# Rows of x and of the output moved by indirect DMAs from GpSimd instead of plain DMAs

### Which function is being tuned?

```python
def reference(x, ctx_768, mask, ...):
    x = x + _L0_xattn_ref(_layernorm(x), ctx_768, ...)        # 16 heads of 16, clip, softmax
    x = x + _L0_ffn_ref(_layernorm(x), w_gate, w_up, w_down)  # 4-bit weights, 16-bit activations
    x = x + _L1_xattn_ref(_layernorm(x), ctx_768, mask, ...)  # 16 heads of 64, a null key, norms
    x = x + _L1_ffn_ref(_layernorm(x), W, b, Wg, bg)          # 8 experts, the top 2 weighted
    return x
```

### What does the change do?

Batches 2 and 3 of x no longer come by two plain DMAs from SyncE: GpSimd issues 16 indirect gathers of one tile, one in each step of tiles 0 to 15. The row numbers come from an iota, so each gather reads the same rows that the plain load read. Each of the 32 output tiles leaves by an indirect scatter from GpSimd, two steps after its own, instead of 16 plain stores from SyncE. GpSimd's loop over the experts' tiles is unrolled. `rows` is a tile of 128 x 32 uint32, and the three new semaphores are those that the code names.

```diff
@@ -872,8 +876,7 @@
                 pr.load(sp)
                 load_x(0, 2)
                 fw.load(sp, c["w"])
-                for b in range(1, B):
-                    load_x(b)
+                load_x(1)
                 pr.load_masks(sp)
                 pr.store_context(sp)
                 pr.store_masks(sp)
@@ -1079,9 +1082,21 @@
                     if a.ok():
                         rsqrt(a, yve, col(c["hrstd"], a), s_ve2, s_rs2)
 
+                def gather_x(t):
+                    pool.indirect_dma_start(
+                        out=c["xs"][:, t * D:(t + 1) * D], out_offset=None,
+                        in_=c["x"].rearrange("b s d -> (b s) d"),
+                        in_offset=bass.IndirectOffsetOnAxis(ap=c["rows"][:, t:t + 1], axis=0),
+                    ).then_inc(c["s_gather"][t // TPB - 2], 16)
+
                 pr.selectors(pool)
+                pool.iota(c["rows"][:], pattern=[[P, NT]], base=0, channel_multiplier=1).then_inc(c["s_rows"], 1)
                 for t in range(FIRST, LAST + 1):
                     body(At(t))
+                    if 0 <= t < 2 * TPB:
+                        if t == 0:
+                            pool.wait_ge(c["s_rows"], 1)
+                        gather_x(2 * TPB + t)
                     if t in DEQ:
                         fw.dequantise(pool, *DEQ[t])
 
@@ -1133,8 +1148,10 @@
                     if new.ok():
                         if new.t0 == 0:
                             dve.wait_ge(s_x0, 16)
-                        if new.t0 == 2 or new.t0 % TPB == 0 and new.t0 > 0:
+                        if new.t0 == 2 or new.t0 == TPB:
                             dve.wait_ge(s_xin[new.t0 // TPB], 16)
+                        if new.t0 in (2 * TPB, 3 * TPB):
+                            dve.wait_ge(c["s_gather"][new.t0 // TPB - 2], 16 * TPB)
                         dve.bn_stats(stats[:, new.p, :], xt(new)).then_inc(s_stat, 1)
 
                     def statistics_done():
@@ -2613,20 +2630,24 @@
                     pool.wait_ge(s_veps, a.of(lambda n: n + 1))
                     pool.tensor_tensor(rstd[:, a.p:a.p + 1], ve[:, a.p:a.p + 1], c["mhalf"][:],
                                        ALU.pow).then_inc(s_rstd, 1)
-            for t in range(FIRST, LO):
+            def scatter(t):
+                pool.wait_ge(s_done, t + 1)
+                pool.indirect_dma_start(
+                    out=out.rearrange("b s d -> (b s) d"),
+                    out_offset=bass.IndirectOffsetOnAxis(ap=c["rows"][:, t:t + 1], axis=0),
+                    in_=xs[:, t * D:(t + 1) * D], in_offset=None).then_inc(c["s_scat"], 16)
+
+            for t in range(FIRST, LAST + 1):
                 body(At(t))
-                yield
-            pipeline(pool, body, LO, LAST, LO, HI)
+                if 0 <= t - 2 < NT:
+                    scatter(t - 2)
+                if t < LO:
+                    yield
+            scatter(NT - 1)
+            pool.wait_ge(c["s_scat"], 16 * NT)
 
         def sync(sp):
-            TO = TPB // 4
-            with sp.Fori(0, NT // TO) as b:
-                sp.wait_ge(s_done, b * TO + TO)
-                sp.dma_start(out.rearrange("b (h t p) d -> (b h) p t d", p=P, t=TO)[bass.ds(b, 1)]
-                             .rearrange("b p t d -> p (b t) d"),
-                             xs[:, bass.ds(b * (TO * D), TO * D)].rearrange("p (t d) -> p t d", d=D)
-                             ).then_inc(s_out, 16)
-            sp.wait_ge(s_out, 16 * (NT // TO))
+            sp.wait_ge(c["s_scat"], 16 * NT)
 
         def vector(dve):
             def body(t):
```

More of the change, by code:

```diff
@@ L149, in _program @@
     ident = sbuf(stack, "ident", [P, P])
+    rows = sbuf(stack, "rows", [P, NT], mybir.dt.uint32)
+    s_rows = stack.enter_context(nc.semaphore("rows"))
+    s_gather = [stack.enter_context(nc.semaphore(f"gather{i}")) for i in range(2)]
+    s_scat = stack.enter_context(nc.semaphore("scattered"))
     mhalf = sbuf(stack, "mhalf", [P, 1])
@@ L175, in _program @@
     first = attention0(nc, sem, sbuf, xt, col, dict(
-        x=x, xs=xs, ident=ident, mhalf=mhalf, pr=pr, ffnw=ffnw, w=w, hmean=hmean, hrstd=hrstd, hamax=hamax))
+        x=x, xs=xs, rows=rows, s_rows=s_rows, s_gather=s_gather, ident=ident, mhalf=mhalf, pr=pr, ffnw=ffnw, w=w, hmean=hmean, hrstd=hrstd, hamax=hamax))
     att0.close()
@@ L185, in _program @@
                                              fold=fold, mw=mw))
-    experts = moe(nc, sem, att, xs, xt, col, dict(w, ident=ident, mhalf=mhalf, mw=mw), out)
+    experts = moe(nc, sem, att, xs, xt, col, dict(w, ident=ident, mhalf=mhalf, mw=mw, rows=rows, s_scat=s_scat), out)
     finish(nc, down, att, experts)
```

### What did one profiled run look like?

How to read it: one execution, slowest core, us unless ns; L and a number is a source line. 1 busy time by engine, 2 the same in 40 slices (tenths; PEclk the granted TensorE clock), 3 DMA queues, 4 the chain that set the end, 5 groups by cost and what they waited for, 6 DMA issues and landing times.

```text
span 1105.0 us, 21065 instructions
## 1 busy us (share of the span) xinstructions
PE 1033.4 (94%) x6538; PEld 878.6 (80%) x6538; DVE 939.7 (85%) x2538; ACT 697.5 (63%) x1848; POOL 467.2 (42%) x527
## 2 busy tenths in 40 slices
PE   7999999998899989787899999999999899999997
PEld 6877878886687756444799999999999878788886
DVE  6899998887776799888667899999988798888885
ACT  2767777674455889678877677777777523333333
POOL 2345454432000588544001366666565543333443
PEclk9999999999899999789899999999999999999999
DMA  9000000000224486699301411011100000000000
GB/s 286 6 1 2 1 1 1 1 2 7 117 115 152 170 280 239 220 349 347 108 1 53 125 51 48 1 49 49 49 1 1 1 11 19 19 19 19 19 19 29
DMA packets 49783, 82.67 MB, mean 75 GB/s; under 512 B 4359, under 2 KB 35423, under 8 KB 49695
## 3 DMA queue, kind: packets, MB, share of 16 engines
q1 hardware_dynamic: 48319, 80.78, 21.5%
q10 hardware_dynamic: 1376, 0.79, 0.3%
HBM read 45.66 MB, written 35.90 MB: 74 GB/s over the span
## 4 chain that ended last, share of the span: by engine, by line
PE 40%; DVE 7%; issue 2%; ACT 2%; POOL 1%; DMA 1%; DVEq 0%; POOLq 0%; ACTq 0%
PE m_ps L2490 12%; PE a_ps L1297 9%; PE a_ps L1367 9%; PE f_ps L2391 4%; PE a_ps L1316 3%; PE m_ps L2514 1%; DMA k_raw<-vw_scratch 1%; PE a_ps L1346 1%; DVE m_xl L2699 1%; PE m_ps L2538 1%; DVE a_sm L1500 0%; ACT f_oq L2373 0%; DVE a_PTl L1524 0%; DVE a_mx L1516 0%; DVE m_g L2686 0%
## 5 line engine op out<-in xcount | busy, mean ns | idle before, releaser
L1388 ACT ACTIVATE a_U<-a_ps,a_mx 128x80 f32<-128x80 f32 x512 | 125.0, 332 | 23.6 <-DVE a_mx L1516 20.6
L1459 POOL TENSOR_TENSOR a_xrs<-a_xve,mhalf 128x1 f32<-128x1 f32 x32 | 31.5, 985 | 150.0 <-DVE a_xve L1588 150.0
L2606 POOL TENSOR_TENSOR m_half<-m_half 128x512 f32<-128x512 f32 x32 | 41.1, 1283 | 117.1 <-ACT m_half L2566 117.1
L1466 POOL TENSOR_TENSOR a_U<-a_U,a_rc 128x1280 f32<-128x1280 f32 x32 | 74.6, 2333 | 35.5 <-DVE a_rc L1506 35.5
L2573 ACT ACTIVATE m_ex<-m_ls 128x8 f32<-128x8 f32 x32 | 6.7, 209 | 131.1 <-DVE m_ls L2662 131.1
L2490 PE MATMUL m_ps<-m_wh,m_xh 128*128 128x512 f32 x256 | 85.6, 415 | 0.0
L2490 PE MATMUL m_ps<-m_wh,m_xl 128*128 128x512 f32 x256 | 80.0, 393 | 0.0
L2490 PE MATMUL m_ps<-m_wl,m_xh 128*128 128x512 f32 x256 | 79.7, 392 | 0.0
L984 PEld LDWEIGHTS a_ps<-vals,a_PT 128*128 128x128 f32 x640 | 76.4, 192 | 2.0 <-issue 0.4
L1516 DVE TENSOR_REDUCE a_mx<-a_ps 128x4 f32<-128x320 f32 x128 | 60.0, 470 | 19.7 <-PE a_ps L1297 19.6
L1098 DVE TENSOR_SCALAR a_U<-a_ps 128x320 f32<-128x320 f32 x128 | 59.2, 483 | 20.5 <-PE a_ps L891 11.6
(11 more groups left out here) (272 smaller groups left out, 3310.7 us busy)
## 6 DMA issues: line engine op xcount, KB each, us to landing
up_scratch<-f_ub SPq DMA_DIRECT2D x24, 512.0 KB, 3.0
f_ul<-up_scratch SPq DMA_DIRECT2D x24, 512.0 KB, 5.6
key_scratch<-p_keys SPq DMA_DIRECT2D x8, 640.0 KB, 6.8
k_raw<-key_scratch SPq DMA_DIRECT2D x8, 640.0 KB, 5.3
k_raw<-vw_scratch SPq DMA_DIRECT2D x4, 1280.0 KB, 6.0
vw_scratch<-p_vw SPq DMA_DIRECT2D x15, 320.0 KB, 5.8
h_scratch<-f_hh SPq DMA_DIRECT2D x8, 512.0 KB, 2.7
h_scratch<-f_hl SPq DMA_DIRECT2D x8, 512.0 KB, 3.1
```

The lines of the kernel that those rows point to most:

```text
L1388: last = act.activation(U[a.p][:, h * KP:(h + 1) * KP], bank(a, g)[:, (h % 4) * KP:(h % 4 + 1) * KP], ACT.Exp, bias=mx[a.p][:, h:h + 1])
L1466: pool.tensor_tensor(heads(U[a.p]), heads(U[a.p]), rc[a.p][:].unsqueeze(2).broadcast_to([P, H, KP]), ALU.mult).then_inc(s_N, 1)
```

### How long did it take before?

| | |
|---|---|
| time, median of 3 runs | 1111.88 us (1108.73 to 1116.33) |
| profiled execution: its span | 1105.0 us |
| busy: PE / DVE / ACT / POOL | 1033.4 / 939.7 / 697.5 / 467.2 us |
| PE, DVE, ACT, POOL busy between 100 and 200 us (first attention) | 97.66, 92.75, 72.37, 50.78 us |
| PE, DVE, ACT, POOL busy between 900 and 1000 us (experts) | 97.25, 88.33, 32.27, 40.29 us |
| loads of x: 3 of 1024 KB, 1 of 768 KB, 1 of 256 KB | 12.8, 11.2 and 4.4 us to landing |

### What happened to the run time?

Change in run time: +0.74%.

The changed kernel takes 1122.59 us (median of 13 runs, 1120.49 to 1125.98); the kernel before, run beside it, 1116.11 us (13 runs, 1108.73 to 1119.96). The ratio is 1.0074 with a 95% interval of 1.0056 to 1.0092: about 8.3 us slower by the ratio (the two medians lie 6.5 us apart). The median is 0.6 us above the top of the forecast range. The kernel before took 4.2 us longer here than the 1111.88 us that the forecast started from.

What follows compares the result with a forecast made beforehand. VectorE and TensorE were taken as busiest in the first attention, TensorE in the experts, so GpSimd's idle time should absorb 48 issues. 1111.9 + 0 to 4 + 1 to 2 - 0.5 gave about 1114 us, range 1108 to 1122.

Steps and rivals of the forecast that it cites:

- An indirect DMA holds GpSimd 1 to 1.5 us: All 48 gathers and scatters: each issue estimated at 1 to 1.5 us of GpSimd, from its own operations of 0.5 to 1.5.
- The scatters hide in the experts' stage: Experts: GpSimd idles 117.1 us over 32 tiles, 3.7 each, waiting for ScalarE, so 32 scatters cost 0 us.
- "Plus 1 to 2 us" at the end: Kernel's end: the last plain store took 2.8 us; the last scatter also needs GpSimd's work, adding 1 to 2 us.
- The slack in the first attention: First attention, gathers at step ends: 12 of 16 free, four steps with an extra weight operation cost 0 to 4 us in all.
- The loads that leave the start save at most 0.5 us: Kernel's start: the two plain loads of x removed there wait for nothing, so at most 0.5 us is saved.
- The strongest way to a slower time: Gather steps: issues hold GpSimd 3 us or slow VectorE, each of 16 growing about 1 us: 1128 us; 16% over 1% slower.

### Why the prediction missed

The forecast was 1114 us, 1108 to 1122, and a change of less than 1%; measured were 1122.59 us and a ratio of 1.0074 (1.0056 to 1.0092). Of the 8.6 us between the two times 4.2 lie in the starting point: the kernel before was taken at 1111.88 us and measured 1116.11 beside the changed one. The rest is the change itself: 6.5 us by the medians and 8.3 by the ratio, where 2.1 were forecast. (The forecast's terms add up to 0.5 to 5.5 us, with 3.0 in the middle.) The main cause of the loss is the end of the kernel. Three scatters are issued one after another behind the last work, and behind the last of them 3.6 us pass without data moving, where a plain store leaves 0.8. This end was priced at 1 to 2 us more than before and measured 5.1. In a kernel with the scatters alone, plain stores for the last three tiles took the ratio from 1.0049 to 1.0001.

- **An indirect DMA holds GpSimd 1 to 1.5 us: right.** Its rows show 0.96 to 1.23 us, and 0.15 to 0.31 us of issue ahead.
- **The scatters hide in the experts' stage: right.** GpSimd's wait for ScalarE falls from 117.1 to 82.2 us. With only the scatters added, and the last three of them replaced by plain stores, the kernel took 1115.19 us, ratio 1.0001 (0.9977 to 1.0025). One premise was misread: GpSimd is not the least busy engine there. Between 900 and 1000 us ScalarE is busy 32.27 us and GpSimd 40.29. The idle time was still enough.
- **"Plus 1 to 2 us" at the end: this step failed, a term sized too small.** From the start of the last addition to the end of the span 3.2 us passed before and 8.3 after. The forecast looked at one scatter. GpSimd took its instructions in order, so the scatters of tiles 29 and 30 stood behind its half additions of tile 31, though their rows had been complete since 1103.1 and 1108.7 us. The three were issued at 1113.30, 1114.84 and 1116.11 us; an estimate from these rows gives the two in front about 2.1 us of the 5.1. The last one by itself was priced too low as well: after its issue ended 4.5 us passed where the plain store had left 2.2. With the scatters alone the kernel took 1120.12 us, ratio 1.0049 (1.0029 to 1.0070): about 5.5 us, and most of the whole loss. With the last three tiles stored from SyncE the end was 2.9 us long and the ratio 1.0001. No run moved fewer than three, so the split between the series and the last scatter stays an estimate.
- **The slack in the first attention: wrong in part.** A step with a dequantisation of 1.47 us in the gather's place lasted 7.83 us like one without, and 12 gathers were taken to be free for that reason, the other four to cost 0 to 4 us. The first six steps were free. Of the next eleven seven lost 0.3 to 1.3 us each, 5.0 together: tile 0 to tile 31 took 233.8 us instead of 228.7. TensorE waited three times behind a gather and a dequantisation in series, as the forecast allowed for, and three times behind a step in which ScalarE casts weights, which it had counted as free. The chain is GpSimd's shift, ScalarE's exponentials, ScalarE's copy of the transposed rows, TensorE's product. The same 16 gathers placed where GpSimd waits 3.3 to 3.7 us for VectorE gave 229.8 us, with the first 30 of the 31 intervals as before; three more operations of 0.55 us behind each late gather gave 247.3 us and a kernel of 1128.23 us. The slack was read from GpSimd's rows alone, but ScalarE's casts draw on it too.
- **What the stage's 5 us cost in the end is open.** With the gathers alone the kernel took 1116.40 us, ratio 1.0010 (0.9989 to 1.0030), about 1 us. That this lies inside the forecast's 0 to 4 us is partly luck, as the steps that lost time are only in part those that it named. In the profiles a later stretch differs by 4 us: from tile 31's addition to the first sigmoid of the FFN 95.1 to 96.3 us passed in the kernel before, in the three with the gathers at the end of the step and in the one with gathers moved forward and the last three tiles stored plainly, 99.0 to 99.8 in the other three. In those three the granted clock fell to 0.50 between 269 and 272 us, while the first attention still had products to do, and stayed there to about 297; in the others it fell only after that stage. One profile of each can't say whether late gathers keep the clock up or whether this was chance.
- **The loads that leave the start save at most 0.5 us: no saving can be seen.** The start varied by 6.9 us between profiles for another reason.
- **The strongest way to a slower time** named gathers that hold GpSimd 3 us or slow VectorE beside it. Neither was seen: VectorE's busy time is 939.5 us after and 939.7 before. A GpSimd-issued DMA can starve while VectorE runs a two-port operation, says the Trainium skill, page "SBUF — State Buffer", section "SBUF: two separate sides". No issue here shows such a stall: the gathers between 100 and 160 us take 1.01 to 1.03 us, and VectorE is 90% busy there.

The sum of the timed parts then reads: about 5.5 us from the end, about 1.1 us (-1.2 to +3.3) from the gathers, together 6.6 of the measured 8.3 us (6.2 to 10.3), within the intervals. With the gathers moved forward and the last three tiles stored by SyncE the rest of the change has a ratio of 1.0022 (1.0003 to 1.0042); these last 2.4 us are not explained.

### What carries over to other kernels?

An engine that issues DMAs in its own order turns the last ones into a queue behind its last work: at the end of a kernel count every issue that stands behind the last operation, not one, and what follows the last issue. Letting SyncE, idle here, issue the last three stores took the 5 us away. An issue of about 1 us is free where its engine waits longer than that for another, and costs when it stands ahead of an operation that a third engine waits for; moving it by one place in the step is enough. Slack read from one engine's rows doesn't hold for steps in which another engine of the chain has extra work too.

### What was not expected of the hardware?

**TensorE's clock at the start.** Both kernels run the same 20 products with wv at the start, each with TensorE idle shortly before. Timelines of TensorE, before and after:

```profile
11.06 2.45 PE L446 MATMUL a_ps<-wv,ctx 96*128 96x64 f32 x20
```

```profile
11.99 4.36 PE L450 MATMUL a_ps<-wv,ctx 96*128 96x64 f32 x20
```

The second lasts nearly twice as long, as at 1.2 instead of 2.4 GHz, though the records of the granted clock say 1.00 there:

```profile
12.00:16.00 4.00, 4.00 (x21) 4.00 (x20) 3.90 (x26) 0.00 (x0) 0.55 (x1) 1.00 1.07 356
```

The records and the durations disagree here, and the durations decide. The Trainium skill, page "TensorE: Matmul & The Clock Gate", section "Seeing it yourself", warns that the clock's trace events on trn2 have been seen to be unreliable; this trace agrees.

Five of the eight profiles show 4.36 or 4.37 us for these products. The place of tile 0's addition, 39.0 to 45.9 us, follows from this and from further stretches up to 45 us in which products take twice their time or the granted clock is below 1.00; the gathers alone had the fast products but a granted clock of 0.78 and 0.74 in the windows from 16 to 45 us, and began tile 0 at 45.7. It does not follow the change: 39.0 for the kernel before and 39.7 with lengthened gathers, 43.2 to 45.9 in the other six. Two single profiles of kernels that differ by 8 us can therefore lie 16.6 us apart.

**The end after a scatter.** With an indirect scatter as the last DMA, 3.6 us passed without data moving before the span ended (1118.0 to 1121.6), and as many in the kernel with the scatters alone; where plain stores came last it was 0.7 to 1.1 us in all six profiles, also in the two with 29 scatters ahead of them. Which part of the program's end takes it was not tried.
